# Attention kernel on eight cores: twenty joined row maxima instead of twelve, and TensorE's order planned with other preferences

**Profiler page.** One profiled execution on the slowest core, in us unless ns is written; L12 is line 12 of the kernel. 1 busy time (PEld: TensorE's weight loads), 2 busy tenths in 40 slices (PEclk: granted clock), 3 DMA queues, 4 the chain that ended last, 5 costly groups with the idle time before them and its releaser, 6 DMA issues.

```text
span 514.5 us, 11012 instructions; the slowest of 8 cores (510.3 to 514.5 us)
## 1 busy us (share of the span) xinstructions
PE 480.2 (93%) x4108; PEld 192.2 (37%) x4108; DVE 422.6 (82%) x1159; ACT 332.1 (65%) x423; POOL 81.5 (16%) x133
## 2 busy tenths in 40 slices
PE   3999887999999999999999999999999999999996
PEld 1466543334333332323232322222222214336885
DVE  3777599899999999999999999999999971115773
ACT  2365515455476767887878788778787888993000
POOL 1744006361202000120000000000101001220321
PEclk9999997899999999999999999999999999999999
DMA  8557724620044000008050000001201003200001
GB/s 208 180 153 166 206 71 62 105 94 23 22 63 83 22 2 22 18 6 119 7 164 1 2 2 2 1 1 34 92 1 42 1 2 105 83 1 2 13 32 42
DMA packets 28647, 29.02 MB, mean 56 GB/s; under 512 B 3729, under 2 KB 27538, under 8 KB 28594
## 3 DMA queue, kind: packets, MB, share of 16 engines
q1 hardware_dynamic: 24770, 22.42, 18.4%
q10 hardware_dynamic: 2704, 2.62, 2.3%
q0 software_dynamic: 1120, 3.28, 2.1%
HBM read 17.44 MB, written 10.75 MB: 55 GB/s over the span
## 4 chain that ended last, share of the span: by engine, by line
PE 52%; DVE 31%; issue 9%; ACT 5%; DMA 1%; POOLq 0%; DVEq 0%; SPq 0%; ACTq 0%; POOL 0%
DVE pmax L2109 19%; PE acc L1824 14%; PE slot L1755 9%; DVE sums L2104 7%; PE score L1786 6%; PE pbank L521 6%; ACT prob L2033 4%; PE pbank L454 2%; DVE sums L2098 2%; DMA x_all<-x_in 1%; PE score L1023 1%; PE acc L1047 1%; DVE pmax L2104 1%; PE score L1848 1%; PE slot L994 1%
## 5 line engine op out<-in xcount | busy, mean ns | idle before, releaser
L2033 ACT ACTIVATE prob<-score 128x1024 f32<-128x1024 f32 (+3 forms) x320 | 269.5, 896 | 67.9 <-PE score L1793 33.3
L2109 DVE TENSOR_REDUCE pmax<-slot 128x1 f32<-128x512 f32 x336 | 210.5, 681 | 3.1 <-PE slot L1755 2.3
L1755 PE MATMUL slot<-kst,qst 64*128 64x512 f16 (+3 forms) x616 | 169.0, 352 | 12.2 <-DVE pmax L2104 6.1
L1824 PE MATMUL acc<-prob,val 128*17 128x512 f32 (+3 forms) x1280 | 149.5, 539 | 0.2 <-ACT yt L2018 0.2
L1786 PE MATMUL score<-qst,kst 64*128 64x512 f16 (+3 forms) x640 | 137.5, 353 | 2.4 <-ACT prob L2033 1.7
L2104 DVE CUSTOM_DVE_ANT_0 sums<-slot,mask_qk 128x256 bf16<-128x256 f32 (+3 forms) x256 | 111.9, 485 | 7.1 <-PE slot L1755 5.1
L1755 PEld LDWEIGHTS slot<-kst,qst 64*128 64x128 f16 x616 | 45.5, 94 | 163.7 <-DVE pmax L2109 102.1
L1786 PEld LDWEIGHTS score<-qst,kst 64*128 64x128 f16 x640 | 36.3, 94 | 47.5 <-ACT prob L2033 37.6
L1793 PE MATMUL score<-mask_kq,pick 64*128 64x64 f16 x512 | 38.8, 192 | 0.0
L1824 PEld LDWEIGHTS acc<-prob,val 128*17 128x17 f32 x1280 | 21.6, 95 | 38.1 <-issue 32.6
L1793 PEld LDWEIGHTS score<-mask_kq,pick 64*128 64x128 f16 x512 | 30.9, 96 | 9.3 <-issue 0.9
(11 more groups left out here) (176 smaller groups left out, 419.8 us busy)
## 6 DMA issues: line engine op xcount, KB each, us to landing
qst<-q_scratch SPq DMA_DIRECT2D x24, 128.0 KB, 5.6
kst<-k_scratch SPq DMA_DIRECT2D x18, 128.0 KB, 4.7
xn_scratch<-xn SPq DMA_DIRECT2D x4, 512.0 KB, 7.9
q_scratch<-part SPq DMA_DIRECT2D x8, 256.0 KB, 3.1
k_scratch<-part SPq DMA_DIRECT2D x8, 256.0 KB, 3.3
y_scratch<-yt POOLq DMA_DIRECT2D x8, 256.0 KB, 2.4
x_all<-x_in SPq DMA_DIRECT2D x3, 512.0 KB, 7.5
earlier<-y_scratch SPq DMA_DIRECT2D x3, 512.0 KB, 4.7
```

Source lines behind the costliest of these rows:

```text
L1755: last = nc.tensor.matmul(slot[w % SLOTS][:, at:at + wd], qst[c % BUFS][rows_of(h), column(n, h), P * i:P * (i + 1)], kst[seg][rows_of(h), ...
L1824: last = nc.tensor.matmul(acc[PAD * h:PAD * h + VW, cut(c, j):CH], val[:, j, VW * (QH * n + h):VW * (QH * n + h + 1)], p[:, h % 2, 0:wd], ...
L2033: nc.scalar.activation(prob[(2 * b + half) % (2 * PROBS)][:, :, 0:wd], score[r % 2][:, :, 0:wd], ACT.Exp, scale=by).then_inc(exp_done, 1)
L2109: last = nc.vector.tensor_reduce(dst, src, AX.X, ALU.max)
```

**Starting point.**

| | us |
|---|---|
| median of 3 runs | 516.2 (514.19 to 517.21) |
| the profiled execution, slowest core | 516.26 |
| its span, first to last instruction (core 5; the others 510.3 to 514.1) | 514.5 |
| busy in it: PE, DVE, ACT, POOL | 480.2, 422.6, 332.1, 81.5 |
| reads of whole chunks by VectorE (L2109) | 336, 210.5 us |
| joined reads (L2098) and joins' positive parts (L2061) | 24 and 12 |
| turns of the cells 7, 8, 9 and 10 copied by VectorE (L2133) | at 176.77, 203.44, 229.86, 256.49 |
| turn of cell 11, turn of cell 15 | at 283.06, at 421.97 |
| last product | at 467.31 |

**Reference program.**

```
xn = _layernorm(x)                              # x: 4 x 2048 x 256
q, k = split(xn @ W_attn); v = xn               # 16 heads of 16
scores = einsum('bhtd,bhsd->bhts', q, k) * scale
scores = where(causal, scores, -1e9)
attn = softmax(scores)
y = einsum('bhts,bhsd->bhtd', attn, v)
...                                             # y2: linear attention on v[t+1] - y[t]
x = x + (y + y2) @ W_proj + ffn(xn)
```

**Patch.** A third query tile, tile 0, and tile 1 of each cell of the third chunk are joined beside tile 2, which makes 12 + 8 = 20 joins. The numbers of the planner are changed: the pace of the scores may start 5 units behind a turn instead of 6, it runs ahead by half a chunk's share instead of 0.3, a join comes 24 units ahead of its reader instead of 20 (and in the first cell of a chunk no earlier than 8 units ahead of the cell), VectorE and ScalarE count as about to run dry at 0.8 and 0.6 us instead of 1.0, and the preferences differ: a peak -0.5 when VectorE is about to run dry and 0.05 otherwise (before -0.4 and 0.0), a join 0 instead of -0.1, a product 0.15 instead of 0.2.

```diff
--- before.py
+++ after.py
@@ -1194,7 +1194,7 @@
 
 
     JOINED_PAIR = PAIR - 1
-    JOINED = {OWN_CHUNK: (2,), OWN_CHUNK + 1: (1, 2)}
+    JOINED = {OWN_CHUNK: (0, 1, 2), OWN_CHUNK + 1: (1, 2)}
     STAGES = 2
 
     def joined(g, i, h):
@@ -1276,9 +1276,9 @@
 
 
     LATER_COLUMNS = 400
-    AFTER_TURN = 6
+    AFTER_TURN = 5
     EARLY = 3
-    LEAD = 0.3
+    LEAD = 0.5
 
     def paces(ring):
 
@@ -1300,11 +1300,11 @@
                      for x in range(len(columns))]
         return pace
 
-    JOIN_AHEAD = 20
+    JOIN_AHEAD = 24
     rungs = [(item, part) for item in ring for part in range(LATER_PARTS.get(item[0], 1))]
     paced = [(at, rung) for at, rung in zip(paces(ring), rungs, strict=True)]
     for g, i in joins:
-        at = join_units[g, i][0] - JOIN_AHEAD
+        at = max(join_units[g, i][0] - JOIN_AHEAD, first_unit[g] - 8 if cells[g][1] == 0 else 0)
         x = next(x for x, (other, (_, part)) in enumerate(paced) if other > at and part == 0)
         paced.insert(x, (at, (("join", g, i), 0)))
     pace, ring = [at for at, _ in paced], [item for _, (item, part) in paced if part == 0]
@@ -1540,11 +1540,11 @@
         peak = 2 * LAST_STEPS
         scored = part = product = turned = added = 0
         while min(len(peaks) - peak, 1) + len(ring) - scored + len(blocks) - product + NE - added:
-            dry_reduce = course.reducing - max(course.issued, min(course.half)) < 1.0
-            dry_exp = course.exping - max(course.issued, min(course.half)) < 1.0
+            dry_reduce = course.reducing - max(course.issued, min(course.half)) < 0.8
+            dry_exp = course.exping - max(course.issued, min(course.half)) < 0.6
             ready = []
             if peak < len(peaks) and ring_at.get(("join", *join_of.get(peak, ())), -1) < scored:
-                ready.append(("peak", peak, 0, -0.4 if dry_reduce else 0.0))
+                ready.append(("peak", peak, 0, -0.5 if dry_reduce else 0.05))
             if (scored < len(ring) and peak > FIRST_SCORES and (peak == len(peaks) or peak >= pace[rung])
                     and (ring[scored][0] != "exp" or product >= ring[scored][1] - 1)):
                 name, b, half = ring[scored]
@@ -1552,11 +1552,11 @@
                     ready.append(("scores", b, half, -0.1 if dry_exp else 0.1))
                 elif name == "join":
                     if (b, half) in joins[:STAGES] or (peak > join_units[joins[joins.index((b, half)) - STAGES]][-1]):
-                        ready.append(("join", b, half, -0.1 if dry_exp or dry_reduce else 0.1))
+                        ready.append(("join", b, half, 0 if dry_exp or dry_reduce else 0.1))
                 else:
                     ready.append(("later", (name, b, half, part), 0, -0.1 if dry_exp else 0.1))
             if product < len(blocks) and ring_at["exp", product, 1] < scored:
-                ready.append(("product", product, 0, 0.2))
+                ready.append(("product", product, 0, 0.15))
             if peak == len(peaks) and turned < min(NE, added + 3):
                 ready.append(("early_turn", turned, 0, 0.2))
             if added < turned - 1 or added < turned == NE:
```

**Predicted.** VectorE was taken to set the pace of the third and fourth chunk, TensorE and ScalarE to share the limit behind the last turn. 516.3 - 9.8 + 2.9 - 7.3 + 0.5 = 502.6 us, range 496.5 to 510.0.

**Effect.** The kernel now needs 2.3% less time.

| | us |
|---|---|
| before, median of 5 runs | 516.3 (514.19 to 517.21) |
| changed, median of 5 runs | 503.67 (503.46 to 504.44) |
| ratio | 0.977, 95% interval 0.975 to 0.979 |
| changed, profiled execution; its span (core 6; the others 498.4 to 501.4) | 503.46; 501.7 |

The time before turn 7 differs by some us from core to core in every run, whatever the kernel (171.6 to 175.8 us before, 172.5 to 175.7 changed). In the later sets some cores ran at a lower granted clock, so kernels are compared by three stretches on cores at a clock of 0.98 or more, and a whole time is given only where all eight cores were at it. The stretches are **third** (turn of cell 7 to turn of cell 11), **fourth** (turn of cell 11 to that of cell 15) and **behind** (from there to the end of the last product); a turn is taken where TensorE begins it (L1767).

A forecast was written before the change was run, and what follows sets the result against it.

The forecast's parts named there:

- Eight joins on VectorE: Cells 8 to 11: each join saves VectorE two reads, 1.22 us, so eight save 9.8 us.
- Rounds of three maxima: About 48 rounds between the turns of cells 7 and 15: VectorE loses up to 0.12 us in each; +2.9 us taken.
- Behind the last turn: After cell 15's turn: fewer halves and products left, 38.7 us where the stretch was 46.0; -7.3 us.
- The wait for cell 15's row: TensorE's first scores of block 144 stall 0.1 to 3.3 us for cell 15's row of maxima; +0.5 us taken.
- ScalarE, nothing: Third chunk: eight joins give ScalarE 7.7 us more work, hidden in its idle time, 89% busy; no time added.
- the rival that ScalarE is bound at 82% or 85.5%: Third and fourth chunk: ScalarE can be no busier among the maxima; 517.8 us (chance 0.05) or 508.4 us (0.08).
- Rounds that cost 2.48 whatever they hold (530.4): The 48 rounds of three maxima: a handoff chain makes each 2.48 us, losing 30.7 us; 530.4 us, chance 0.07.
- Joins that save nothing (509.5): Joined reads: VectorE waits for late positive parts as long as it saves; 509.5 us, chance 0.06.

The follow-up runs named there:

- experiment 12: Changed kernel with the same twenty joins and other planner numbers (peak preference -0.59 and 0.07 for -0.5 and 0.05): 500.0 us, one execution.
- the joins alone: Also called 1: the twenty joins with the planner numbers of the kernel before; three stretches sum to 297.4 us against 292.0 before.
- the order alone: Also called order only: changed kernel with the 12 joins of before; stretches sum to 288.3 us against 292.0 before, one whole time 516.59 us.
- joins and peak number: Also called 9: twenty joins, old planner numbers except peak preference 0.05 for 0.0; 508.94 us, ratio 0.985 to the kernel before.
- experiment 11: Changed kernel with all four query tiles of the third chunk's cells joined (24 joins for 20) and other planner numbers: 499.85 us, one execution.
- 5: Changed kernel with one number back, a peak's preference 0.0 instead of 0.05 while VectorE is not about to run dry: 514.9 and 515.44 us.

**Why the prediction was right, and where it was not.**

The time forecast was 502.6, measured 503.67, inside the range of 496.5 to 510.0; 503.46 for the profiled execution against its sum. The 12.8 us between the profiled executions are the 12.7 of the three stretches, where the terms added up to 13.7. The terms missed by more than this 1.0, one of them by 1.9, and partly made up for each other.

- **Eight joins on VectorE, -9.8.** Right in mechanism, and nearly in size. VectorE's busy time between the turns fell by 9.0. A whole read lasts 0.683 us and the next begins 0.612 behind it, so each read that has to wait loses 0.07 us of that overlap beside the wait itself. There are 21 such waits now for 10 before; 11 times 0.07 would be the 0.8 us that are missing.
- **Rounds of three maxima, +2.9.** The term that was mis-sized: 4.8 in its place, namely 4.0 us more idle time and the 0.8 just told. The third chunk fell 8.2 instead of 9.8 and the fourth grew by 3.1. I took half of 0.12 us a round, because the banks would cover the rest. Such a round takes 2.03 us, 0.19 over VectorE's 1.84 and not 0.12, and over 48 rounds that would be 9 us, of which not quite half was covered. The 0.12 came from one row of 1.96 us, which the prediction says stood alone. It did not: the trace before has nine such rounds of whole blocks in the fourth chunk and four in the third, 1.99 us on average, which would have given 0.15. The upper end of that term, 5.8, was the nearer one.
- **Behind the last turn, -7.3.** Right. 38.5 us for 38.7: -7.6.
- **The wait for cell 15's row, +0.5.** Not there: 0.03 us at most. The row was in time 4.6 us behind the turn, where I had it at 5.0 to 8.2, and TensorE came to it then, not at 4.9. It missed a wait by little: in experiment 12, with less work in between, the scores begin 4.4 us behind the turn after 0.63 us of waiting.
- **ScalarE, nothing.** Right. It is busy 124.8 of 142.6 us, 87.5%, in the fourth chunk (I had 89), and with half its work that chunk gains 1.0 us. Both sizes of the rival that ScalarE is bound at 82% or 85.5% are excluded.
- **Rounds that cost 2.48 whatever they hold (530.4).** Excluded by 33 rounds of 2.03. Its place was right, though: TensorE's round is the limit there.
- **Joins that save nothing (509.5).** Not in this kernel, where no positive part was late. But with before's planner numbers they are late in 13 of 20 joins, VectorE is idle 15.3 us there, more than the joins save it, and the stretches are 5.4 us longer than before.

That last point bounds what the right total says. The sum has the joins and the order as terms of their own, and each holds only beside the other: the runs put +5.4 for the joins alone and -3.7 for the order alone. The prediction had the condition in this rival, with the leads of the changed kernel against it, but no term or chance says that those leads come from the new preferences.

The price of an order can be read off the runs now. A product moved in front of the last turn saves 1.5 us behind it (7.6 / 5). In the fourth chunk, against before's 58, seven cost 3.1 us, four 2.0 (order only), five 2.5 (joins and peak number), nine 4.5 and ten 5.3 (12 and 11): 0.44 to 0.53 each. (In 5 four cost 3.1, of which 1.5 are late positive parts.) By the rounds it should be about 4 x 2.03 - 3 x 2.54 = 0.5, as one more product turns three rounds of four maxima (2.54 us on average before) into four of three. So moving one gains 1.0, while each join gains 1.1 to 1.2 if it is in time (4.4 / 4 between 12 and 11, and the 1.22 of the prediction).

**Open:** why the third chunk of the order-only kernel is 1.8 us longer than before's, with the same 45 products (VectorE is idle 4.7 us there for 2.7, and one cell's first scores wait 1.1 us for their row, which none did before, but no run took these apart); and what a lead of 2 maxima or more gives beside positive parts in time, as no run changed the lead alone.

**What to carry to other kernels.**

Work taken from the engine that sets the pace counts only if what replaces it is issued early enough by the engine that feeds it, so price such a change together with the order, and run each half alone before believing either. Where several engines come within some 10% of each other, take the unit that repeats (here from product to product), write down each engine's time in it for each of its forms, over all of them and not from one row, and see which is longest; the cost of more such units is the difference of the forms, not of the busy shares. Where a greedy planner breaks near-ties, a preference of 0.05 us can be worth more than a change of the mathematics: between the experiments 1 and 9 it was worth 12.9 us.

**What the runs showed of the hardware that I had not expected.**

- Halving the columns of each product (1.05 to 0.63 us) shortened the round of three maxima by only 0.15 us on the average, from 2.03 to 1.88, since VectorE, at 99.6%, was next by that little.
- VectorE's read of a bank is 0.683 us long and costs 0.612 only when another follows at once, so 11 waits more went with 0.8 us less saved beside the waits themselves.
- Idle time of the weight loading need not be lost time of TensorE: 0.43 us ahead of a row's first scores went with 0.03 us between the multiplications.
- ScalarE was busy 130.7 of 144.8 us, 90%, in the fourth chunk of experiment 11, among the maxima, without being the limit.
